# Clipping ternary weights six pieces ahead, with four value buffers, and reordering the start of a state-space scan

**Profile.** How to read it: one execution, slowest core, us unless ns; L and a number is a source line. 1 busy time by engine, 2 the same in 40 slices (tenths; PEclk the granted TensorE clock), 3 DMA queues, 4 the chain that set the end, 5 groups by cost and what they waited for, 6 DMA issues and landing times.

```text
span 4169.1 us, 50960 instructions; the slowest of 8 cores (4142.1 to 4169.1 us)
## 1 busy us (share of the span) xinstructions
PE 3851.9 (92%) x17772; PEld 1710.8 (41%) x17772; DVE 1544.5 (37%) x2256; ACT 1504.2 (36%) x2192; POOL 368.6 (9%) x469
## 2 busy tenths in 40 slices
PE   7869999998999999999999887999999997657998
PEld 3334433343444444444444333444444443222443
DVE  4888414434111011001101266333333335754234
ACT  2323222312333342334333212444444442545335
POOL 0131101510000000000000000000010010000000
PEclk9979995899999999999999998999999997999999
DMA  7222430146999999899897503999999993345568
GB/s 181 64 69 46 79 57 1 36 109 159 255 238 236 230 228 246 210 223 257 206 231 192 171 6 83 170 164 163 172 166 162 172 167 54 114 142 172 197 204 268
DMA packets 199160, 656.43 MB, mean 157 GB/s; under 512 B 27176, under 2 KB 27496, under 8 KB 198720
## 3 DMA queue, kind: packets, MB, share of 16 engines
q1 hardware_dynamic: 154112, 505.48, 42.6%
q0 software_dynamic: 44800, 147.70, 24.4%
HBM read 740.66 MB, written 25.17 MB: 184 GB/s over the span
## 4 chain that ended last, share of the span: by engine, by line
PE 82%; DVE 6%; DMA 5%; issue 3%; ACT 2%; DVEq 2%; ACTq 0%; SPq 0%; POOL 0%; POOLq 0%
PE pb L668 21%; PE pb L523 19%; PE pb L535 11%; PE pb L568 7%; PE pb L786 7%; PE pb L614 3%; PE pb L971 2%; DMA fdw<-fdT 2%; DMA wu<-wuT 2%; PE pb L759 1%; DVE td L1296 1%; PE pb L756 1%; PE pb L955 1%; DVE maxc L1255 1%; PE pb L682 1%
## 5 line engine op out<-in xcount | busy, mean ns | idle before, releaser
L568 PE MATMUL pb<-z,td 128*128 128x512 bf16 x2048 | 476.8, 380 | 118.3 <-DVE td L1296 104.0
L523 PE MATMUL pb<-rms,wg 128*128 128x512 bf16 x2048 | 474.2, 386 | 21.5 <-DMA wu<-wuT 14.8
L668 PE MATMUL pb<-xq,tqg 128*128 128x512 bf16 x2048 | 466.6, 381 | 15.1 <-DVE xq L1203 15.1
L1633 ACT ACTIVATE p0w<-p0w 128x1024 f32<-128x1024 f32 x384 | 401.4, 1048 | 186.5 <-DMA p0w<-fgT 87.8
L523 PE MATMUL pb<-rms,wu 128*128 128x512 bf16 x2048 | 462.9, 379 | 0.0
L668 PE MATMUL pb<-xq,tqu 128*128 128x512 bf16 x2048 | 462.9, 379 | 0.0
L535 PE MATMUL pb<-g,wd 128*128 128x512 bf16 x2048 | 445.0, 379 | 0.0
L1012 DVE TENSOR_TENSOR g<-stile,pb 128x512 bf16<-128x512 bf16 x128 | 88.0, 687 | 803.6 <-ACT stile L1570 803.6
L568 PEld LDWEIGHTS pb<-z,td 128*128 128x128 bf16 x2048 | 194.1, 98 | 381.0 <-issue 173.5
L1647 ACT ACTIVATE fdw<-fdw,c_abc 128x1024 int32<-128x1024 f32 x192 | 219.3, 1145 | 267.4 <-DMA fdw<-fdT 262.0
L523 PEld LDWEIGHTS pb<-rms,wg 128*128 128x128 bf16 x2048 | 202.3, 99 | 274.6 <-issue 42.8
(11 more groups left out here) (237 smaller groups left out, 3735.5 us busy)
## 6 DMA issues: line engine op xcount, KB each, us to landing
fdw<-fdT SPq DMA_DIRECT2D x192, 512.0 KB, 5.5
p0w<-fgT SPq DMA_DIRECT2D x128, 512.0 KB, 16.3
p0w<-fuT SPq DMA_DIRECT2D x128, 512.0 KB, 9.5
p0w<-fdT SPq DMA_DIRECT2D x128, 512.0 KB, 9.0
wt<-fgT SPq DMA_DIRECT2D x128, 512.0 KB, 7.3
wt<-fuT SPq DMA_DIRECT2D x128, 512.0 KB, 8.6
wg<-wgT POOLq DMA_DIRECT2D x64, 512.0 KB, 6.7
wu<-wuT POOLq DMA_DIRECT2D x64, 512.0 KB, 10.6
```

Source lines behind the costliest of these rows:

```text
L523: i = e.matmul(pb[p + 4 * ni][:, 0:512], b[f"{w}{m % 2}"][:, j * 128:(j + 1) * 128], b["rms2"][:, j * T + n0:j * T + n0 + 512], start=(j = ...
L568: i = e.matmul(pb[4 + g % 2][:, 0:512], b["td"][:, p * 1024 + (j % 8) * 128:p * 1024 + (j % 8) * 128 + 128], b["z8"][:, j * T + n * 512:j ...
L668: i = e.matmul(pb[wi + 2 * ni][:, 0:512], b[f"{tq}{m % 2}"][:, j * 128:(j + 1) * 128], b["xq"][:, j * T + n0:j * T + n0 + 512], start=(j = ...
L1633: e.activation(w, w, AF.Abs, accum_out=col).then_inc(s("p0_act"), 1)
```

**Old kernel.**

| what | value |
|---|---|
| median of 3 runs | 4176.25 us (4170.27 to 4242.45) |
| the profiled execution's own time | 4170.91 us |
| its span (slowest core, core 0) | 4169.1 us |
| the other cores | 4142.1 to 4164.5 us |
| PE busy | 3851.9 us (92%) |
| DVE busy | 1544.5 us (37%) |
| ACT busy | 1504.2 us (36%) |
| mean granted TensorE clock, core 0 | 0.955 |

**Computes.**

```python
def step(h, t):                                   # the scan of the mixer
    h = h * dA_t[:, :, None, None] + einsum('bh,bhp,bhn->bhpn', dt_t, x_t, B_t)
    y = einsum('bhpn,bhn->bhp', h, C_t)
y = rmsnorm((ys + D * x) * silu(z), ssm_norm_w) @ out_proj_w.T

def act_quant(x):      # per token, 8 bits
    scale = 127 / clip(max(abs(x), -1), EPS);  return clip(round(x * scale), -128, 127) / scale
def weight_quant(w):   # ternary
    scale = clip(mean(abs(w)), EPS);           return clip(round(w / scale), -1, 1) * scale
def h_bitlinear(x, w):
    return act_quant(fwht(x)) @ weight_quant(w).T
gate, up = h_bitlinear(x, w_gate), h_bitlinear(x, w_up)
out = h_bitlinear(silu(gate) * up, w_down)        # w_down: 2048 x 8192
```

**Change tried.**

- Down stage: VectorE clips piece i + 6 where it clipped i + 1, and does so ahead of the rotation work of that piece; ScalarE rounds correspondingly earlier. During the first visit 14 pieces are clipped instead of 9.
- The first four loads of down weights wait until the scatter of `z8` is complete; the stores and residual loads of the down stage keep their distance to the clips (`+ LEAD` in `down_io`).
- Four buffers `qt` instead of two between VectorE's scaling and ScalarE's rounding.
- Scan: four z groups instead of two stand at its beginning, two of them around the first transpose and two after the first two decays; these four alternate between two PSUM banks. Decays and exponents run two units ahead instead of one.

```diff
+LEAD = 6
+    ("qt2", 193, 128, 512, I16), ("qt3", 194, 128, 512, I16),
@@ sync_program
             if i < 4:
                 e.wait_ge(s("q_w"), 253 + i)
+                for par in range(2):
+                    e.wait_ge(s(f"z_st{par}"), 16 * 64)
...
             if i == 4:
-                e.wait_ge(s("z_st1"), 16 * 64)
                 e.wait_ge(s("ev_g"), 128)
@@ down_io
-                p = 8 * v + 17 if k == len(ns) - 1 else 8 * v + 13
+                p = 8 * v + (17 if k == len(ns) - 1 else 13) + LEAD
@@ tensor_mixer
-        for k in range(30):
+        for k in range(28):
@@ tensor_groups
-            if g >= 3:
+            if g >= len(GROUPS) - 2:
+                e.wait_ge(s("ip_ev"), g - 1)
+            elif g >= 3:
                 e.wait_ge(s("ip_ev"), g - 2)
@@ bank
-        return g % 3 if g < len(GROUPS) - 2 else 7 - len(GROUPS) + g
+        return g % 3 if g < len(GROUPS) - 4 else 5 + (g - len(GROUPS)) % 2
@@ tensor_scan
-        e.wait_ge(s("ip_ev"), last - 2)
+        e.wait_ge(s("H0"), 1)
+        self.tensor_groups(e, last - 4, last - 3)
+        self.tensor_turn(e, 0, 8)
+        self.tensor_groups(e, last - 3, last - 2)
+        e.wait_ge(s("ip_ev"), last - 4)
...
-        e.wait_ge(s("H0"), 1)
-        self.tensor_turn(e, 0, 8)
         self.tensor_decay(e, 0)
-        self.tensor_groups(e, last - 2, last - 1)
         self.tensor_bc(e, 0)
-        self.tensor_groups(e, last - 1, last)
+        self.tensor_decay(e, 1)
+        self.tensor_groups(e, last - 2, last)
         for k in range(64):
+            if k + 2 < 64:
+                self.tensor_decay(e, k + 2)
             if k + 1 < 64:
-                self.tensor_decay(e, k + 1)
                 self.tensor_bc(e, k + 1)
@@ vector_program
         for k in range(64):
             self.vector_zpr(e, 0, k)
-            if k % 8 == 7:
-                self.vector_td(e, k // 8 + 1)
+            if k % 5 == 4:
+                self.vector_td(e, k // 5 + 1)
+        self.vector_td(e, 13)
 
         for v, (m, ns) in enumerate(VISITS):
             for q in range(8):
+                if 8 <= 8 * v + q < 8 * len(VISITS) - LEAD:
+                    self.vector_td(e, 8 * v + q + LEAD)
                 if 1 <= v < EARLY:
                     for w in (2 * q, 2 * q + 1):
                         self.vector_rot(e, c, 16 * (v - 1) + w)
-                if 8 <= 8 * v + q < 8 * len(VISITS) - 1:
-                    self.vector_td(e, 8 * v + q + 1)
@@ vector_zpr
-        if a >= 2:
-            e.wait_ge(s("zq"), a - 1)
-        e.tensor_tensor(b[f"qt{a % 2}"], ...
+        if a >= 4:
+            e.wait_ge(s("zq"), a - 3)
+        e.tensor_tensor(b[f"qt{a % 4}"], ...
@@ scalar_program
+        self.scalar_td(e, 2)
         for k in range(64):
             self.scalar_zq(e, k)
-            if k % 8 == 7:
-                self.scalar_td(e, k // 8 + 2)
+            if k % 5 == 4:
+                self.scalar_td(e, k // 5 + 3)
+        self.scalar_td(e, 15)
         for v in range(1, len(VISITS)):
             for q in range(8):
+                if 8 * v + q + LEAD + 2 < 8 * len(VISITS):
+                    self.scalar_td(e, 8 * v + q + LEAD + 2)
...
-                if 8 * v + q + 2 < 8 * len(VISITS):
-                    self.scalar_td(e, 8 * v + q + 2)
@@ scalar_scan
         self.scalar_turn(e, "xtb0", 8)
+        self.scalar_groups(e, len(GROUPS) - 3, len(GROUPS) - 2)
         self.scalar_exp(e, 0)
+        self.scalar_exp(e, 1)
         self.scalar_groups(e, len(GROUPS) - 2, len(GROUPS))
         for k in range(64):
-            if k + 1 < 64:
-                self.scalar_exp(e, k + 1)
+            if k + 2 < 64:
+                self.scalar_exp(e, k + 2)
```

More of the change, by code:

```diff
@@ L1285, in vector_zpr @@
         e.wait_ge(s("h64_mm"), u + 1)
-        if a >= 2:
-            e.wait_ge(s("zq"), a - 1)
-        e.tensor_tensor(b[f"qt{a % 2}"], self.pb[u % 4][:, 0:512], b[f"zbc{ni}"], OP.mult).then_inc(s("z_pr"), 1)
+        if a >= 4:
+            e.wait_ge(s("zq"), a - 3)
+        e.tensor_tensor(b[f"qt{a % 4}"], self.pb[u % 4][:, 0:512], b[f"zbc{ni}"], OP.mult).then_inc(s("z_pr"), 1)
     def vector_td(self, e, i):
@@ L1639, in scalar_zq @@
         e.wait_ge(s("z_pr"), a + 1)
-        e.activation(b["z8"][:, o:o + 512], b[f"qt{a % 2}"], AF.Identity).then_inc(s("zq"), 1)
+        e.activation(b["z8"][:, o:o + 512], b[f"qt{a % 4}"], AF.Identity).then_inc(s("zq"), 1)
     def scalar_td(self, e, i):
@@ L1708, in scalar_mixer @@
         e.wait_ge(s("lfl_ld"), 16 * 24)
-        self.scalar_groups(e, zg, len(GROUPS) - 2)
+        self.scalar_groups(e, zg, len(GROUPS) - 3)
         self.scalar_scan(e)
```

**Predicted.** TensorE was taken to bound the kernel almost everywhere except the down projection's opening half visits. Savings of 76, about 8, about 5, 3 and 3 us, less about 2, were summed to -93 us: 4083 us, range 4026 to 4110.

**Outcome.** Run time went down by 3.3%.

The changed kernel took 4039.99 us (median of 4 runs, the lowest 4026.02 us). Against the kernel before, run beside it, the ratio is 0.9666, with a 95% interval of 0.9617 to 0.9714: 3.3% faster, about 139 us of 4170. (The median of before in that comparison, 4209.35 us, holds disturbed runs; the ratio leaves them out.) The profiled execution took 4037.93 us with a span of 4036.2 us on its slowest core, where the one before had 4169.1 us: 133 us less.

What follows compares the result with a forecast made beforehand.

Steps and rivals of the forecast that it cites:

- a loop between the clip, the rotation work and TensorE: Seven opening half visits of the down projection: clip, rotation work and TensorE's small matmuls wait in turn; TensorE idle 80.3 of 200 us.
- The term for these visits: Seven half visits with rotation work: VectorE's own work becomes the limit, 22.5 us a visit instead of 33.3, giving back 76 us.
- The first visit: First visit of the down projection: takes four more clips, about 2 us slower.
- The wait for a load behind these visits: Load wait (7.75 us and its neighbour) after the seven half visits, before the long unbroken matmuls: about 8 us go.
- The last visits: Last visits of the down projection: about 5 us of waits for loads go.
- The scan: Scan: fuller start gives 3 us; if the clock stays at 1.00 on all cores, 50 us more, to about 4030 us, chance 0.28.
- closed gaps: Start of the scan: filling TensorE's gaps there gives 3 us.
- The doubt "it was busy at 0.50 all along": Scan, about 615 to 750 us: TensorE almost wholly busy at clock 0.50, so the 50 us clock gain was given only 0.28.
- The scatter: Scatter of `z8`: without the first loads beside it, it gives 3 us.
- The rival that would have made the kernel slower: Down projection: a clip six ahead with its load late holds up rotation work, 36 us a visit, about 4190 us; slower 0.03.

**Why the prediction was right, and where its sum was off.**

The prediction said: a loop between the clip, the rotation work and TensorE holds up the half visits; the change opens it; 93 us go, to 4083 us, with a range of 4026 to 4110. The measured 4040 us lie in the range, and the direction and the mechanism were right. The gain, 139 us by the ratio and 133 us by the two profiles, was half as large again.

**The main cause is the open loop.** Visits 1 to 7 went from 234.0 to 135.0 us, 99 of the 133 us. Before, VectorE's clip of the next piece stood in its program behind two slots of rotation work, which waited for small matmuls that TensorE issued only among the matmuls of the piece before; TensorE stood 80.3 us of 200 before the clips. With the clip put back to one piece ahead and behind the rotation work, and all else as changed, these visits took 232.5 us and TensorE again waited 89.5 us for clips. Either half of the remedy opens the loop: the clip one piece ahead but in front of the rotation work gave 138.8 us, and six pieces ahead but behind it gave 134.0 us, both with the four value buffers in place. That load time was not what counted in these visits is shown by the first of the two, which hides no more of it than before.

**The term for these visits was mis-sized.** The step was that VectorE's clips, maxima and scalings, 37.3 + 36.9 + 32.8 = 107 us in six visits or 18 us a visit, become the limit, at 21 us with two result operations and 22.5 with some coupling. Measured were 135.0 / 7 = 19.3 us a visit, which makes about 22 of the 40 us that the sum fell short of the 133. The sum took the time of one VectorE operation, 0.69 us, for its pace. Where several stand one behind the other they start closer together, as in these rows of the changed kernel (core 0, in order of time: start us, us, what):

```profile
3597.65 0.68 DVE L1305 TENSOR_SCALAR td<-fdw 128x1024 bf16<-128x1024 int32 x1
...
3598.25 1.88 DVE L1264 TENSOR_REDUCE maxc<-pb 128x1 f32<-128x512 f32 x3
...
3600.05 0.68 DVE L1305 TENSOR_SCALAR td<-fdw 128x1024 bf16<-128x1024 int32 x1
```

The clip and the three maxima start within 3600.05 - 3597.65 = 2.40 us, 0.60 us each. So 18.3 rotation operations and 8 clips a visit need 15.8 us instead of 18. The two result operations put off the next clip by 1.8 us, not 3 (3602.44 to 3604.21 us on this core), so VectorE's work is about 17.6 us a visit, an estimate from these rows. The Trainium skill's page "VectorE: DVE Perf Modes", section "The DRAIN you can't avoid", says that an operation which is not held may start before the one in front has finished; these rows agree. TensorE's own work, three slots in 3.48 us or 18.6 us a visit while the maxima are taken, had become the floor; the sum had added up only VectorE.

**The first visit came out the other way.** It was forecast 2 us slower, for "four more clips" (there are five: 14 for 9), and the four value buffers were given nothing. The clips cost 45.6 - 42.0 = 3.6 us, as the kernel with 9 clips and four buffers shows, but the buffers gave 10 to 12: with four instead of two the visit takes 42.0 us instead of 52.2 at 9 clips, and 45.6 instead of 57.3 at 14. VectorE had waited 8.0 us there for ScalarE to have read a buffer, in a row of the kernel before (core 0, 3534 to 3586 us: busy us, mean ns | idle before) that was not among those that the sum used:

```profile
L1288 DVE TENSOR_TENSOR qt<-pb,zbc 128x512 int16<-128x512 f32 x62 | 39.9, 684 | 8.0 <-ACT z L1640 8.0
```

The buffers give 7 us more in visits 1 to 7, where the second half is quantized (142.0 us with two, 135.0 with four).

**The wait for a load behind these visits** was given 8 us, from a load of 7.75 us in the chain of waits. The double visits that follow it (8 to 15) gave only 2.1 us, 223.1 to 221.0. The load's time in the chain was not TensorE's idle time: in this stretch of the kernel before TensorE was busy 221.33 of 224 us on core 0.

**The last visits** gave 8.9 us for the 5 forecast. They have no rotation work, and with the clip one piece ahead they kept the time of before (121.4 us) wherever it stood; so it is the distance that counts there, as a cushion against loads that come late: TensorE waited 8.8 us for clips there before, 7.5 us with the clip one piece ahead in front, and not at all after the change (core 0 of each). In the chain of waits of the kernel before, a load, a rounding, a clip and the next load of the same buffer follow one another from 4047 to 4155 us.

**The scan** was given 3 us for its closed gaps, and 50 us with a chance of 0.28 if the clock stayed up on all cores. Neither came: it gave 14 us in the profiled pair. The clock fell on all cores there, but later, or for a shorter time. With the old order (two profiled executions, 16 cores) it fell 13 to 15 us after the first decay on every core (on 11 of them it had also been low for 3.4 us right behind that decay), and the scan took a median of 205.5 us. With the new order (five kernels whose scan is alike, 40 cores) it fell after 19 or 23 us on 13 cores, after 36 us on one, after 54 us on 18 and not at all on 8; the median was 184.1 us, and 155.6 us where it never fell. The doubt "it was busy at 0.50 all along" was sound, but the choice between all and nothing was not. What does it is the second unit of lead of the decays and exponents: with the new start but one unit of lead, the clock fell after 12 to 13 us on all eight cores and the scan took 200.3 us. The traces show where it falls: on all 56 cores that lost the clock it first went low for long during a wait of TensorE or within 1.5 us of its end. With one unit of lead, old start or new, that wait was 1.1 to 1.2 us, for a product of VectorE 11 or 12.7 us after the first decay (24 cores). The second unit takes it away; there the fall came at a later wait of 0.65 or 0.76 us for a state of VectorE (32 cores). The eight cores that never lost the clock had these shorter waits too, so a wait goes with each fall, but not each wait brings one. In the whole time, which the slowest core sets, with the scan put back the profiled execution took 4062.82 us, 25 us above the changed kernel's 4037.93 (one execution each). The closed gaps alone gave about 2 us for the 3 forecast: the first decay began at 601.8 us instead of 603.6 in the profiled pair (medians over the cores).

**The scatter** was given 3 us for having the loads out of its way. Its last transfer took 10.06 us before and 9.95 us after, and the stretch that it ends did not change. The term was nothing. The rival that would have made the kernel slower, a clip that holds up the rotation work because its load is late, did not come to bear: in the seven visits VectorE's clips waited 0.4 us for ScalarE's rounding on core 0 and at most 6.3 us (core 3), and every core's visits took 133 to 137 us.

Left open: no run undid the wait of the first loads alone; the kernels that lost the lead had it too. No run had two units of lead with the old start of the scan. Nor is it settled why the same short wait costs one core the full clock and not another.

**What to carry to other kernels.**

When the idle time of one engine names a short operation of another, read what stands in front of that operation in its own engine's program: if it waits for the first engine, the two take turns, and moving the operation ahead of it, or further ahead in time, opens the loop (either alone took at least 95 of 99 us here). To price what is left, use the pace of operations that follow one another, not the time of a single one, and take the floors of both engines. A two-buffer hand-over between two engines deserves a look at its own wait: 8 us of waiting in a stretch became 10 to 12 us of gain with four. And a load in the chain of waits is not yet idle time of the engine that counts: 7.75 us there were worth 2.1.

**What the runs showed of the hardware.**

TensorE's clock in the scan showed two levels and nothing between, 0.50 and 1.00. It stayed at 0.50 on a core whose TensorE the profile shows busy 20.00 of 20.00 us (core 7 of the changed kernel, 700 to 720 us), and it stayed at 1.00 in the half visits of the kernel before with TensorE busy 29.83 of 50 us (3650 to 3700 us); on three cores of the kernel with distance and place of the clip put back it stayed at 1.00 through the whole scan, busy 36.41 of 40 us in one stretch (core 0; us, then busy us of PE, PEld, DVE, ACT and POOL, granted clock, DMA share, GB/s):

```profile
640.00:680.00 40.00, 36.41 (x291) 15.77 (x290) 26.62 (x64) 16.66 (x24) 7.24 (x2) 1.00 0.01 1
```

The Trainium skill's page "TensorE: Matmul & The Clock Gate", section "What's actually happening", says that the clock has two levels, set by how busy TensorE has been. The two levels agree with these rows; how busy the profile shows TensorE to be does not tell the level. In the kernel with the scan's new start but one unit of lead the fall on core 1 came with a wait of 1.12 us, and the matmuls behind it, though almost without a gap, did not bring the clock back until the square sums of the scan's second half joined them: on all 56 cores of the eight profiled executions where it had fallen, it came back 1.5 to 35.4 us after the first of these, 61 to 140 us after the fall. That the square sums bring it back is not shown; on one core of the kernel with the old scan put back it fell once more behind them.

The clock's history under one and the same scan program differs between cores and executions: on 40 cores the scan took 155.6 to 200.7 us.
